# A recommendation tower on one core: six tables by load instead of seven, and another order of loads, gathers and picks

## The edit

Six middle tables are loaded instead of seven, and five fields are gathered instead of four. Tables 2 and 3 are loaded whole by SyncE, each into two slots; tables 0, 1, 4 and 5 still come as a half load and an accumulating half. Accumulating loads 2 and 3 no longer stand ahead of the gathers for the second half of the batch. The small takes all run together. The one-hots of table 0 are made before the first pass and those of tables 1 to 4 beside its four units; tables 0 and 1 are picked before the last two transposes of unit 1. The last fields are now three (12 gathers for group 0, 36 for groups 1 to 3).

```diff
-NMID = 7
+NMID = 6
+ADDED = (0, 1, 4, 5)
+SLOT_OF = (0, 1, 2, 0, 2, 3)
...
 def mid_hots_beside(g, m):
-    return [(g, 2 * m), (g, 2 * m + 1)] if g < HOT_RING else []
+    return [(g + 1, 2 * m), (g + 1, 2 * m + 1)]
...
 # sync
+            sp.dma_start(slot_of(0), mids[0][:, 0, :]).then_inc(d_mid[0], 16)
+            sp.dma_start(slot_of(1), mids[1][:, 0, :]).then_inc(d_mid[1], 16)
...
+            sp.wait_ge(featT_done, len(FEAT_BANKS))
+            sp.dma_start(slot_of(2), mids[2]).then_inc(d_mid[2], 16)
+            sp.wait_ge(mid_summed, 2)
+            sp.dma_start(slot_of(3), mids[3]).then_inc(d_mid[3], 16)
+            sp.wait_ge(mid_summed, 3)
+            sp.dma_start(slot_of(4), mids[4][:, 0, :]).then_inc(d_mid[4], 16)
+            sp.dma_start(slot_of(5), mids[5][:, 0, :]).then_inc(d_mid[5], 16)
...
 # gpsimd
             pool.wait_ge(picked, SMALL_PICKS)
-            add_half_rows(2)
-            add_half_rows(3)
             for t in range(TILES // 2 + 1, TILES):
                 gather(0, t)
             for t in range(TILES // 2, TILES):
                 gather(1, t)
+            pool.wait_ge(picked, mid_picks(2))
             add_half_rows(4)
-            for f in range(NFIRST, NBIG):
+            for t in range(GT):
+                gather(NFIRST, t)
+            add_half_rows(5)
+            for f in range(NFIRST + 1, NBIG):
                 for t in range(GT):
                     gather(f, t)
-                add_half_rows(5 + f - NFIRST)
             pool.wait_ge(picked, mid_picks(NMID))
...
 # scalar
+            for i in range(2 * GROUPS):
+                mid_hot(0, i)
...
             for g in range(GROUPS):
                 early_part(g)
-            for k in range(HOT_RING, NMID):
-                for i in range(2 * GROUPS):
-                    mid_hot(k, i)
+            for i in range(2 * GROUPS):
+                mid_hot(NMID - 1, i)
...
 # vector
-            small_take(0)
-            small_take(1)
+            for g in range(GROUPS):
+                small_take(g)
             dve.wait_ge(d_dense, 16)
             early_small(first)
             big_rows(0, 0, 2)
             big_rows(1, 0, 2)
             early_big(first)
-            small_take(2)
-            small_take(3)
...
             early_big(second)
+            mid_take(0)
+            mid_take(1)
             mid_sums(3)
-            for k in range(NMID - 1):
-                mid_take(k)
-                if k + RING < NMID:
-                    mid_sums(k + RING)
+            mid_sums(4)
+            mid_take(2)
+            mid_sums(5)
+            mid_take(3)
+            mid_take(4)
             late_body(0)
             last_take()
...
 # tensor
+            for i in range(2 * GROUPS):
+                mid_dist(0, i)
...
                     if g + 1 < GROUPS and m >= MT1 - KE:
+                        if g == 1 and m == MT1 - KE:
+                            mid_pick(0)
+                            mid_pick(1)
                         transposes(g + 1, m - (MT1 - KE))
-            for k in range(NMID):
+            mid_pick(2)
+            for i in range(2 * GROUPS):
+                mid_dist(NMID - 1, i)
+            for k in range(3, NMID):
                 mid_pick(k)
-                if k + HOT_RING < NMID:
...
```

More of the change, by code:

```diff
@@ L43 @@
 LAST0 = MID0 + NMID
-assert (NSMALL, NBIG, MID0, LAST0, FIELDS) == (21, 4, 23, 30, 32)
+assert (NSMALL, NBIG, MID0, LAST0, FIELDS) == (21, 5, 23, 29, 32)
 HALF = P // 2
@@ L248, in dlrm_tower @@
         d_small = [sem(f"d_small{c}") for c in range(CHUNKS)]
-        d_half = [sem(f"d_half{i}") for i in range(NSLOT)]
-        d_sum = [sem(f"d_sum{i}") for i in range(NSLOT)]
+        d_mid = [sem(f"d_mid{k}") for k in range(NMID)]
+        d_added = {k: sem(f"d_added{k}") for k in ADDED}
         d_w1 = sem("d_w1")
@@ L285, in z_bank, with slot_of @@
             return psZ[:, 0, :] if u < GROUPS or c == 0 else psD[:, 0, :]
+        def slot_of(k):
+            flat = slots[:, :, :].rearrange("p s c -> p (s c)")
+            return flat[:, SLOT_OF[k] * SLOT:(SLOT_OF[k] + (1 if k in ADDED else 2)) * SLOT]
         block = ctx.enter_context(nc.Block())
@@ L295, in _ @@
                              small[:, c * SLOT:(c + 1) * SLOT]).then_inc(d_small[c], 16)
-            for k in range(NMID):
[L297 to L308, removed]
+            sp.dma_start(slot_of(0), mids[0][:, 0, :]).then_inc(d_mid[0], 16)
+            sp.dma_start(slot_of(1), mids[1][:, 0, :]).then_inc(d_mid[1], 16)
+            sp.dma_start(dense_sb[:, :, :], dense).then_inc(d_dense, 16)
+            sp.dma_start(b1_sb[:, :], b1).then_inc(d_vec, 16)
+            sp.dma_start(b2_sb[:, :], b2).then_inc(d_vec, 16)
+            sp.dma_start(w3_sb[:, :], w3).then_inc(d_vec, 16)
+            sp.dma_start(w1_sb[:, :, :], w1).then_inc(d_w1, 16)
+            sp.wait_ge(featT_done, len(FEAT_BANKS))
[5 more added lines that the diff above has]
+            sp.dma_start(slot_of(5), mids[5][:, 0, :]).then_inc(d_mid[5], 16)
             sp.wait_ge(hot_done, mid_hots(NMID))
@@ L333, in add_half_rows @@
             def add_half_rows(k):
[L335 to L338, removed]
+                pool.wait_ge(d_mid[k], 16)
+                pool.dma_start(slot_of(k), mids[k][:, 1, :], accum_op=ALU.add,
+                               max_dma_last_dim=2 * SLOT).then_inc(d_added[k], 16)
             for t in range(3):
@@ L539, in mid_sums @@
                 r = k % RING
-                dve.wait_ge(d_sum[k % NSLOT], 16 * (k // NSLOT + 1))
+                dve.wait_ge(d_added[k] if k in ADDED else d_mid[k], 16)
                 if k >= RING:
                     dve.wait_ge(picked, mid_picks(k - RING + 1))
-                v.reduce_sum(msums[:, r, :], slots[:, k % NSLOT, :].rearrange("p (r d) -> p r d", d=DH),
+                v.reduce_sum(msums[:, r, :], slot_of(k).rearrange("p (r d) -> p r d", r=QM),
                              axis=AX.X).then_inc(mid_summed, 1)
@@ L863, in _ @@
                     if g + 1 < GROUPS and m >= MT1 - KE:
+                        if g == 1 and m == MT1 - KE:
+                            mid_pick(0)
+                            mid_pick(1)
                         transposes(g + 1, m - (MT1 - KE))
-            for k in range(NMID):
+            mid_pick(2)
+            for i in range(2 * GROUPS):
+                mid_dist(NMID - 1, i)
+            for k in range(3, NMID):
                 mid_pick(k)
-                if k + HOT_RING < NMID:
-                    for i in range(2 * GROUPS):
-                        mid_dist(k + HOT_RING, i)
             pe.wait_ge(d_w2, 16)
@@ L957 @@
     for k in range(NMID):
-        arrays[f"mid{k}"] = padded(MIDDLE[k], P, QM).reshape(P, QM, 2, DH).transpose(0, 2, 1, 3).reshape(P, 2, SLOT)
+        arrays[f"mid{k}"] = padded(MIDDLE[k], P, QM)
+        if k in ADDED:
+            arrays[f"mid{k}"] = arrays[f"mid{k}"].reshape(P, QM, 2, DH).transpose(0, 2, 1, 3).reshape(P, 2, SLOT)
     for n, f in enumerate(GATHERED):
```

## The computation

```python
e = jnp.stack([tbl_0[ids[:, 0]], ..., tbl_31[ids[:, 31]]], axis=1)   # 2048 x 32 x 64
s = jnp.sum(e, axis=-1)                                             # 2048 x 32
z = s[:, ROW] * s[:, COL]                                           # 496 pairs of fields
h = jnp.concatenate([z, dense_ctx], axis=1)                         # 2048 x 512
h = jnp.maximum(h @ W_top1 + b_top1, 0.0)                           # 512 x 512
h = jnp.maximum(h @ W_top2 + b_top2, 0.0)                           # 512 x 256
y = h @ W_top3                                                      # 256 x 1
```

## Baseline

| | before |
|---|---|
| median of 3 runs | 257.07 us (256.15 to 258.56) |
| profiled execution, its own time | 257.77 us |
| its span in the profile | 256.0 us |
| granted TensorE clock, mean | 0.837 |
| PE busy | 185.6 us (72%) |
| DVE busy | 123.8 us (48%) |
| ACT busy | 94.6 us (37%) |
| POOL busy | 72.2 us (28%) |
| queue q0 (accumulating loads and gathers) | 13.34 MB |
| queue q1 (plain loads) | 19.67 MB |

### One profiled run, no edit

How to read it: one execution, slowest core, us unless ns; L and a number is a source line. 1 busy time by engine, 2 the same in 40 slices (tenths; PEclk the granted TensorE clock), 3 DMA queues, 4 the chain that set the end, 5 groups by cost and what they waited for, 6 DMA issues and landing times.

```text
span 256.0 us, 3464 instructions
## 1 busy us (share of the span) xinstructions
PE 185.6 (72%) x1416; PEld 106.3 (42%) x1416; DVE 123.8 (48%) x204; ACT 94.6 (37%) x180; POOL 72.2 (28%) x79
## 2 busy tenths in 40 slices
PE   0497928939897005999867687479394199999996
PEld 0251306728453004454537356453151045456645
DVE  1899604786995008000898967963403120251210
ACT  2399905822673202673623540011110213342121
POOL 1407781000877786000000000047777100000000
PEclk9997556998999555899975968959798589999998
DMA  7999999990799999995000002001111000000000
GB/s 188 408 425 410 390 400 313 216 188 6 124 219 312 359 345 215 222 224 109 0 3 0 3 0 85 0 10 26 27 26 26 10 3 1 0 0 3 0 0 1
DMA packets 7072, 33.88 MB, mean 132 GB/s; under 512 B 2128, under 2 KB 2256, under 8 KB 5520
## 3 DMA queue, kind: packets, MB, share of 16 engines
q0 software_dynamic: 3952, 13.34, 24.9%
q1 hardware_dynamic: 2880, 19.67, 19.8%
q10 hardware_dynamic: 224, 0.65, 0.9%
HBM read 33.64 MB, written 0.01 MB: 131 GB/s over the span
## 4 chain that ended last, share of the span: by engine, by line
PE 51%; DVE 16%; issue 8%; DMA 7%; POOL 6%; ACT 5%; another core or an unknown queue 5%; SPq 0%; DVEq 0%; ACTq 0%
PE psH L814 18%; PE psH L823 10%; POOL rows L327 5%; PE psL L759 5%; DMA rows<-in_big,ids_sb 5%; PE psL L773 5%; PE psD L729 4%; DVE msums L544 4%; DVE s L563 4%; DVE prods L555 3%; PE psL L834 3%; ACT area L390 3%; DMA q_sb<-in_qconst 2%; PE psZ L791 2%
## 5 line engine op out<-in xcount | busy, mean ns | idle before, releaser
L814 PE MATMUL psH<-mask_z,w_sb 128*128 128x512 f32 x128 | 63.5, 634 | 9.2 <-ACT slots L457 7.4
L327 POOL DMA_INDIRECT rows<-in_big,ids_sb x40 | 39.0, 976 | 25.7 <-issue 11.6
L327 POOL DMA_INDIRECT slots<-in_big,ids_sb x24 | 23.0, 957 | 75.9 <-PE psL L773 68.9
L814 PEld LDWEIGHTS psH<-mask_z,w_sb 128*128 128x128 f32 x128 | 24.7, 202 | 36.4 <-issue 22.3
L823 PE MATMUL psH<-lot,feat_w 128*128 128x512 f32 x64 | 30.2, 619 | 4.5 <-issue 4.5
L656 DVE TENSOR_TENSOR lot<-psH,lot 128x512 f32<-128x512 f32 x16 | 11.0, 690 | 40.1 <-PE psH L814 34.1
L773 PE MATMUL psL<-msums,hotm 128*128 128x98 bf16 x112 | 19.8, 230 | 13.0 <-DVE prods L555 13.0
L555 DVE TENSOR_TENSOR prods<-psL,maskm 128x392 f32<-128x392 f32 x28 | 15.3, 563 | 25.4 <-PE psL L773 25.2
L544 DVE TENSOR_REDUCE msums<-slots 128x98 f32<-128x3136 f32 x7 | 23.9, 3413 | 0.1
L791 PE MATMUL psZ<-ident,area 128*128 128x128 f32 x48 | 8.7, 311 | 17.7 <-DVE area L592 16.9
L390 ACT ACTIVATE hotm<-psD 128x512 bf16<-128x512 f32 x28 | 14.7, 600 | 17.8 <-DVE prods L555 17.8
(11 more groups left out here) (73 smaller groups left out, 311.4 us busy)
## 6 DMA issues: line engine op xcount, KB each, us to landing
slots<-in_mid SPq DMA_DIRECT2D x7, 1568.0 KB, 26.1
slots<-in_mid POOLq DMA_DIRECT2D x7, 1568.0 KB, 18.3
lot<-in_small SPq DMA_DIRECT2D x4, 1568.0 KB, 14.5
w_sb<-in_w SPq DMA_DIRECT2D x1, 1024.0 KB
rows<-in_big,ids_sb POOLq DMA_INDIRECT x40, 14.9
feat_w<-in_w SPq DMA_DIRECT2D x1, 512.0 KB, 3.5
hotc_sb<-in_hotc ACTq DMA_DIRECT2D x1, 432.0 KB, 5.6
slots<-in_big,ids_sb POOLq DMA_INDIRECT x24
```

What stands on the lines that cost most here:

```text
L327: pool.indirect_dma_start(out=rows[:, f, t, :] if f < NFIRST else rows_last[t // GT][:, f - NFIRST, t % GT, :], out_offset=None, in_=big[f ...
L814: last = t_.matmul(psH[:, n % 2, :], w1_sb[:, k0 + c, m * P:(m + 1) * P], zT[:, u % 2, c, :], start=(c == 0), stop=(c == KE - 1))
```

## On the chip

Change in run time: -3.6%.

The changed kernel takes 247.78 us (median of 10 runs, 246.44 to 250.06) against 257.20 (256.15 to 259.17) before: a ratio of 0.9636, 95% interval 0.9593 to 0.9679, or 9.4 us less. Its profiled execution has a span of 247.9 us, a mean granted clock of 0.826, and 249.75 us as its own time.

The account below looks back on a forecast made before the run. The prediction took the kernel as a relay of stages, with two waits holding TensorE: gathered rows behind accumulating loads, and seven table picks. 257 - 29 (picks ending sooner) + 7 (given back at the end) = 235 us, range 225 to 249.

Parts of the forecast that it names:

- The picks end near 140 us, 29 before today's.: Table picks behind the first pass: pass ends near 114 us, four tables take about 24, picks end near 140, not 169.
- The accumulating loads ahead of the gathers hold their rows; without them these land near 80 us.: First pass, second half of the batch: the fifteen gathers follow at about 60 us and land near 80 instead of 97.2.
- One table fewer saves a pick.: Behind the first pass: four tables stand instead of seven; a pick there had taken 8.3 us or more.
- The rows for group 1, the first that are gathered behind the picks, come 5 us later.: Tail: group 1 needs twelve gathers rather than eight, 1.25 us apart, so its rows come 5 us later behind the picks.
- The stops of 5.0 and 7.8 us: Tail, while gathers are issued: these stretches behind an unknown releaser were expected again, perhaps a little longer.
- The prediction's way to the slow side: Unexplained stops grow with the gathers (17 to 30 us), add 5 lands late, picks save only 12: 263 us.
- 5 to 7 us back in all.: Tail: what the change adds at the end, with 36 gathers instead of 24, was counted as 5 to 7 us back.

## Afterwards

### Why the prediction was right in its direction and wrong in its size

The main cause of the measured outcome: the change brings the last table pick (the lookup of a loaded table by one-hot matmuls) forward by 27.3 us (from 169.1 to 141.8), and the longer row of indirect gathers behind it, 36 where there were 24, gives 19.1 us back (from the last pick to the end, 86.9 us before and 106.0 after); 8.1 us are left in the profiled spans (256.0 to 247.9), 9.4 in the medians, where 22 were forecast. That the gathers take it is shown by leaving them out, 213.8 us instead of 247.8, by loading the same bytes with 36 plain loads of SyncE, 215.5 us, and by loading one table more and gathering one field less, with all else of the change kept: 240.5 us. The measured 247.8 us lies inside the range, 225 to 249, but at its slow end, and not by the sum.

- *The picks end near 140 us, 29 before today's.* Right: 141.8. With the takes together the fifteen gathers started at 61.2 us, where two accumulating loads had started at 64.1, so 3 us sooner and not 5; the first pass ended at 117.6 (forecast 114), and what stands behind it took 24.2 (forecast 24).
- *The accumulating loads ahead of the gathers hold their rows; without them these land near 80 us.* Right in kind, too large. The rows landed at 87.9 us, 6.9 after the last gather was issued, while the load of table 3 (3.1 MB, 77.5 to 88.0 us) kept the DMA engines full; the forecast left next to no time between the last issue (79 us, by its own pace) and landing. With the two loads put back ahead of the gathers, and all tables in halves again, the kernel took 253.1 us, by the ratios 4.2 more than the changed kernel. The Trainium skill ("DMA: Bandwidth & Descriptors", section "SWDGE vs HWDGE vs iDMA") says that a single queue is allocated to GpSimd's transfers. That fits rows that come later behind such loads; only the run with the loads put back bears on it here, and there they came 2.9 us later.
- *One table fewer saves a pick.* Right by itself: with seven tables and the rest of the change the picks ended 9.7 us later (there the loads of the table halves, 13.3 and 12.0 us, stand on the chain, so this is not the price of a pick alone). But the field then has to be gathered, and that costs 18.8 us of tail: the net is a loss of 7.6 us. The prediction set only 5 to 7 us against the table saved.
- *The rows for group 1, the first that are gathered behind the picks, come 5 us later.* Right: TensorE waited 10.1 us for them instead of 4.5.
- *The stops of 5.0 and 7.8 us in which TensorE waits behind an unknown releaser, while gathers are issued, come again, perhaps a little longer.* This is the step that failed. They became 9.1 and 13.3 us, 9.6 more in all. They had been noted as stretches beside the gathers without a cause; taken as a fixed cost, they were carried over instead of being scaled with the row of gathers. The two stops summed to 12.8 and 12.5 us with 24 gathers in the tail (the kernel before, and the changed one with seven tables), 11.5 in the changed kernel with 24 of them, 22.5 and 21.8 with 36 (the changed kernel, and with the loads put back), and to nothing without them. The prediction's way to the slow side named this growth (wait and stops together from 17 to 30 us): it came in full, 17.3 to 32.6, and only the other half of that way, picks that save no more than 12 us, did not. Its 263 us does not come out of its own terms, which give 257 - 12 + 13 = 258.
- *5 to 7 us back in all.* 19.1 were measured: 5.6 for the rows, 9.6 for the stops, and the rest, about 4, because layer blocks around them ran slower. The granted clock there, by the changed kernel's windows (start:end us and length; busy time and count of PE, its weight loads, DVE, ACT and POOL; then clock, DMA share and GB/s):

```profile
169.00:193.00 24.00, 5.03 (x9) 1.45 (x7) 3.08 (x12) 1.43 (x3) 13.64 (x15) 0.63 0.11 21
193.00:202.00 9.00, 8.60 (x14) 3.74 (x15) 2.09 (x4) 2.24 (x4) 0.00 (x0) 0.66 0.00 0
202.00:248.00 46.00, 43.80 (x160) 24.73 (x158) 8.62 (x20) 11.93 (x20) 0.00 (x0) 0.95 0.00 1
```

After the idle stops the clock was 0.66, and the next twelve matmuls took 8.26 us. In the kernel before, whose clock from 203 to 211 us was 0.76, they took 6.80:

```profile
203.98 6.80 PE psH L814 x12
```

At 0.5 the engine is at its lower level of 1.2 GHz, at 1.0 at 2.4 GHz.

Corrected sum: 256.0 - 27.3 + 5.6 + 9.6 + 4.0 = 247.9 us, the span.

### What to carry to other kernels

Count what a change adds to a row of indirect gathers by what goes on beside it, and not by the 1.25 us that each takes to issue: here 24 of them behind the last pick made the tail 17 to 18 us longer than none, 36 made it 36 us longer. A stretch that the profile can't explain is not a constant; look at which engine's counts end it and what runs beside it, and let it grow with that when the change makes more of it. And weigh both sides of a trade in the stage where each acts: a table fewer saved 9.7 us in one stage and cost 18.8 in the next.

### What the runs showed of the hardware

- TensorE's completions reached the other engines up to 21 us late in the last part of a long row of indirect gathers, with the last ones 0.06 us apart some 4 to 6 us after the last gather was issued (199.4 and 203.2 us before, 186.9 and 192.6 after, 170.8 and 175.1 with 24 of them). 36 plain loads of the same size from SyncE did not do it, and with a pause behind group 1's gathers the count came in time (171.6 us). In the fifteen gathers from 61.2 to 81.1 us of the changed kernel TensorE worked from 67.9 us on, and its counts came at most some 2 us late, near the end; in the fourteen from 19.2 us on, with two accumulating loads behind, a count came some 7 us late, in all eight kernels, those without gathers in the tail included. By which mechanism the counts are held, why one transpose count got through in mid-row (178.6 us), and whether it is the kind of transfer, the length of the row or the scattered rows, was not settled.
- During the stops of the tail DMA was only 0.10 to 0.11 busy (21 GB/s in the changed kernel), so there it is not a matter of bandwidth.
- 36 plain loads of 32 KB were issued in 17.1 us, 0.48 us each; an indirect gather of the same size took 1.25 us of GpSimd.
